# Last tile's pieces in three transfers with four summed by TensorE, and each group's first norm ahead of the rotation

### What is the reference?

```python
def reference(x, ctx_512, g_xattn, g_ffn, ...):
    x = x + tanh(g_xattn[0]) * _L0_xattn_ref(_layernorm(x), ctx_512, ...)
    x = x + tanh(g_ffn[0]) * _L0_ffn_ref(_layernorm(x), ...)
    return x

# attention: 16 heads
q_hk = (hidden_q @ Wq.T).reshape(Bv, Sv, H, K)
q_big = apply_rope(einsum('bshk,hkq->bshq', q_hk, w_kc_q))
...
attn = softmax(scores)
ctx_c = einsum('bhsl,bld->bhsd', attn, kv_r)
...
# experts
topv, topi = top_k(x @ gate_w.T, 8)
rw = softmax(topv)
out = sum over the 8 chosen experts of rw * ((silu(gate) * up) @ dp_w.T)
out = out + sigmoid(x @ sh_gate1_w.T) * sh_out
```

### What does the change do?

The norm of the first batch of each group moves from slot 2 to slot 1 and its transposes from slot 3 to slot 2. The first product of the last output pass waits for the ranks of batch 12 instead of for all of that batch's routing. In the last stage, the last tile's 8 pieces come in three transfers (4, 2 and 2 pieces); TensorE adds the first four to the bank that holds base and shared part, the vector engine sums the other four in three adds, and GpSimd has no part in the last tile.

```diff
--- before.py
+++ after.py
@@ -136,10 +136,10 @@
 def slots(g, i):
 
     at = START[LEFT[g]][i]
-    whole = {"turn": at + 3, "router": at + 4, "choose": at + 5, "rank": at + 7, "place": at + 8}
+    whole = {"turn": at + (3 if i else 2), "router": at + 4, "choose": at + 5, "rank": at + 7, "place": at + 8}
     if g:
         whole.update({f"scatter {k}": at + 9 + (k * 7 // 8 if i == 2 else k) for k in range(TOP)})
-    return {"stats": max(0, at - 2), "norm": max(2, at), **(whole if i < GB - LEFT[g] else {})}
+    return {"stats": max(0, at - 2), "norm": at if i else 1, **(whole if i < GB - LEFT[g] else {})}
 
 
 def between(g, slot):
@@ -498,6 +498,7 @@
         s_sh_tr, s_sh_out, s_sh_tanh, s_sh_wt, s_sh_v, s_sh_w = s_qp, s_qd, s_hk_hi, s_qd_hi, s_hk_lo, s_qd_lo
         s_p_pair, s_p_add, s_p_sum, s_base_in = s_radd, s_xlow, s_x2, s_zero
         s_p_out, p_out_from = s_x[:NC], 16 * B // NX
+        (s_end_four, s_end_pair, s_end_last), ended = s_x[NC:NC + 3], 16 * B // NX + 16
 
         def wait_attention_over(eng):
             eng.wait_ge(s_route, NR * B)
@@ -803,8 +804,13 @@
             def load_parts(i):
                 if i >= NC:
                     sp.wait_ge(s_p_pair, QC * NQ + i - NC + 1)
-                sp.dma_start(p_in[i % NC][:], parts[SPARE + i * P * KY:SPARE + (i + 1) * P * KY, :].rearrange("(p k) c -> p k c", k=KY))\
-                    .then_inc(s_p_in[i % NC], 16)
+                rows_in = parts[SPARE + i * P * KY:SPARE + (i + 1) * P * KY, :].rearrange("(p k) c -> p k c", k=KY)
+                if i < CT - 1:
+                    sp.dma_start(p_in[i % NC][:], rows_in).then_inc(s_p_in[i % NC], 16)
+                else:
+                    sp.dma_start(p_in[i % NC][:, 0:4, :], rows_in[:, 0:4, :]).then_inc(s_end_four, 16)
+                    sp.dma_start(p_in[i % NC][:, 4:6, :], rows_in[:, 4:6, :]).then_inc(s_end_pair, 16)
+                    sp.dma_start(p_in[i % NC][:, 6:8, :], rows_in[:, 6:8, :]).then_inc(s_end_last, 16)
 
             for i in range(NC):
                 load_parts(i)
@@ -990,7 +996,7 @@
                         pe.wait_ge(s_exp, RT * (batches[-1] + 1))
                 if p == NG and h == 0:
                     pe.wait_ge(s_exp, RT * B)
-                    pe.wait_ge(s_route, NR * (B - GB + 1))
+                    pe.wait_ge(s_route, NR * (B - GB) + R_RANKED)
                 if part != "first":
                     for step, b in beside(p, h):
                         finish(step, b)
@@ -1200,7 +1206,12 @@
                 if i >= 3:
                     pe.wait_ge(s_p_sum, B + i - 2)
                 pe.matmul(bank[5 + i % 3][:], sh_wt[i % 2][:], shared_out[:], start=True, stop=False)
-                pe.matmul(bank[5 + i % 3][:], ident[:], base_in[i][:], start=False, stop=True).then_inc(s_sh_out, 1)
+                m = pe.matmul(bank[5 + i % 3][:], ident[:], base_in[i][:], start=False, stop=i < CT - 1)
+                if i == CT - 1:
+                    pe.wait_ge(s_end_four, ended)
+                    for k in range(4):
+                        m = pe.matmul(bank[5 + i % 3][:], ident[:], p_in[i % NC][:, k, :], start=False, stop=k == 3)
+                m.then_inc(s_sh_out, 1)
 
             for i in range(CT + 2):
                 if i < CT:
@@ -1621,6 +1632,20 @@
                 dve.wait_ge(s_p_add, B + 2 * i + 1)
                 dve.tensor_tensor(k[:, 0:2, :], k[:, 0:2, :], k[:, 2:4, :], ALU.add).then_inc(s_p_add, 1)
 
+            def add_pair():
+                k = p_in[(CT - 1) % NC]
+                dve.wait_ge(s_end_pair, ended)
+                dve.tensor_tensor(k[:, 4, :], k[:, 4, :], k[:, 5, :], ALU.add).then_inc(s_p_add, 1)
+
+            def add_last():
+                i = CT - 1
+                k = p_in[i % NC]
+                dve.wait_ge(s_end_last, ended)
+                dve.tensor_tensor(k[:, 6, :], k[:, 6, :], k[:, 7, :], ALU.add).then_inc(s_p_add, 1)
+                dve.wait_ge(s_p_add, B + 2 * (i + 1))
+                dve.wait_ge(s_p_out[i % NC], p_out_from + 16 * (i // NC))
+                dve.tensor_tensor(p_sum[i % NC][:], k[:, 4, :], k[:, 6, :], ALU.add).then_inc(s_p_pair, 1)
+
             def add_base(i):
                 o = p_sum[i % NC]
                 dve.wait_ge(s_p_pair, QC * NQ + i + 1)
@@ -1631,10 +1656,14 @@
             dve.tensor_scalar(tanh_quarter[:], tanh_g[:, 1:2], 0.25, None, ALU.mult).then_inc(s_pad, 1)
             dve.wait_ge(s_pad, 6)
             for i in range(-AHEAD, CT + 1):
-                if 0 <= i < CT:
+                if 0 <= i < CT - 1:
                     add_six(i)
+                if i == CT - 1:
+                    add_pair()
                 if i + AHEAD < CT:
                     shared_product(i + AHEAD)
+                if i == CT:
+                    add_last()
                 if i >= 1:
                     add_base(i - 1)
 
@@ -2034,7 +2063,7 @@
 
             behind_loop(pool, body)
 
-            for i in range(CT):
+            for i in range(CT - 1):
                 k = p_in[i % NC]
                 pool.wait_ge(s_p_add, B + 2 * (i + 1))
                 if i >= NC:
```

### What did one profiled run look like?

The page is one execution under the profiler, slowest core; times in us unless marked ns, Lnnn a source line. Parts: engine busy times, 40 slices in busy tenths (PEclk is TensorE's granted clock), DMA queues, the critical chain, the costliest instruction groups (busy, mean ns, idle before and its releaser), DMA issues.

```text
span 1543.1 us, 25067 instructions
## 1 busy us (share of the span) xinstructions
PE 1419.2 (92%) x7674; PEld 1165.1 (76%) x7674; DVE 1147.3 (74%) x2601; ACT 672.1 (44%) x1558; POOL 783.3 (51%) x858
## 2 busy tenths in 40 slices
PE   6999899899999989999989999986399999989985
PEld 5767787777788777778877778864388999979742
DVE  5777783298987269989528988544488999979587
ACT  3332673011476011177301137431277777867521
POOL 4555673145775458877345786325344344334322
PEclk9999999999999999999999999998599999999998
DMA  7898896355697757830365763295899999999698
GB/s 238 298 313 314 274 286 193 112 167 188 215 307 219 265 162 246 253 122 8 104 217 191 243 216 113 86 341 180 239 331 327 332 357 366 373 339 338 206 429 344
DMA packets 164359, 380.10 MB, mean 246 GB/s; under 512 B 20200, under 2 KB 55682, under 8 KB 162434
## 3 DMA queue, kind: packets, MB, share of 16 engines
q1 hardware_dynamic: 136182, 286.33, 55.5%
q0 software_dynamic: 20608, 62.28, 11.8%
q10 hardware_dynamic: 7436, 29.88, 6.0%
HBM read 238.82 MB, written 139.59 MB: 245 GB/s over the span
## 4 chain that ended last, share of the span: by engine, by line
PE 71%; DVE 10%; DMA 9%; issue 5%; POOL 2%; ACT 2%; SPq 1%; POOLq 0%; another core or an unknown queue 0%; DVEq 0%; ACTq 0%
PE bank L822 18%; PE bank L824 17%; PE bank L823 17%; PE bank L926 8%; PE bank L955 4%; DMA p_in<-parts 3%; PE bank L1124 2%; DMA parts<-y_sb,to_row 1%; DMA w_ex<-in_w_ex 1%; PE bank L914 1%; PE bank L904 1%; DMA out<-p_sum 1%; DVE prob_t0l L1309 1%; POOL slot_rows L1962 1%; ACT prob L1705 1%
## 5 line engine op out<-in xcount | busy, mean ns | idle before, releaser
L1940 POOL TENSOR_TENSOR q_rope<-q_rope,q_sin 128x448 f32<-128x448 f32 x192 | 215.7, 1153 | 147.4 <-DVE q_sin L1274 146.8
L2020 POOL DMA_INDIRECT parts<-y_sb,to_row x140 | 138.3, 988 | 221.0 <-ACT y_sb L1846 191.4
L1946 POOL TENSOR_TENSOR prob<-prob,row_inv 128x375 f32<-128x375 f32 x219 | 176.8, 814 | 88.7 <-DVE row_inv L1296 86.5
L1962 POOL DMA_INDIRECT slot_rows<-rows,pos_i x112 | 109.7, 980 | 104.2 <-DVE count L1384 76.8
L1274 DVE TENSOR_TENSOR q_sin<-bank,sin_q 128x448 f32<-128x448 f32 (+1 forms) x256 | 158.5, 619 | 4.0
L926 PE MATMUL bank<-q_rope,m_w 128*128 128x448 f32 x384 | 155.7, 541 | 2.8 <-issue 1.8
L1288 DVE TENSOR_REDUCE row_max<-bank 128x1 f32<-128x375 f32 x224 | 118.9, 535 | 36.8 <-PE bank L824 36.4
L1705 ACT ACTIVATE prob<-bank,row_max 128x375 f32<-128x375 f32 x224 | 128.3, 573 | 9.1 <-DVE row_max L1288 9.1
L1846 ACT ACTIVATE y_sb<-bank,own 96x512 f32<-96x512 f32 (+4 forms) x140 | 90.9, 687 | 68.6 <-PE bank L824 62.0
L955 PE MATMUL bank<-ident,prob 128*125 128x128 f32 x672 | 113.6, 279 | 7.1 <-DVE prob_t0l L1309 3.6
L1270 DVE TENSOR_TENSOR q_rope<-bank,cos_q 128x448 f32<-128x448 f32 x192 | 118.3, 616 | 0.0
(11 more groups left out here) (364 smaller groups left out, 4399.1 us busy)
## 6 DMA issues: line engine op xcount, KB each, us to landing
w_ex<-in_w_ex SPq DMA_DIRECT2D x64, 768.0 KB
slot_rows<-blank SPq DMA_DIRECT2D x64, 612.0 KB
p_in<-parts SPq DMA_DIRECT2D x14, 2048.0 KB, 16.9
m_w<-m_dram SPq DMA_DIRECT2D x48, 192.0 KB
x_g<-slot_rows ACTq DMA_DIRECT2D x16, 476.0 KB
wq_s0h<-wq_dram SPq DMA_DIRECT2D x24, 256.0 KB
wq_s0l<-wq_dram SPq DMA_DIRECT2D x24, 256.0 KB
wq_s1h<-wq_dram SPq DMA_DIRECT2D x24, 256.0 KB
```

Of the source, the lines that this page charges most:

```text
L1940: pool.tensor_tensor(o[:, c, :], o[:, c, :], q_sin[:, c, :], ALU.add).then_inc(s_radd, 1)
L1946: pool.tensor_tensor(prob[i][:], prob[i][:], row_inv[:, i:i + 1].to_broadcast([P, L]), ALU.mult)\
L1962: pool.indirect_dma_start(slot_rows, bass.IndirectOffsetOnAxis(ap=pos_i[i][:, k:k + 1], axis=0), rows[i][:], None).then_inc(s_slots[i], 16)
L2020: pool.indirect_dma_start(parts, bass.IndirectOffsetOnAxis(ap=to_row[x % NROW][0:size, t:t + 1], axis=0), y_sb[x % NY][t][0:size, :], None)\
```

### What were the times without the change?

| | before |
|---|---|
| time, median of 3 runs | 1543.54 us (1543.45 to 1543.58) |
| time of the profiled execution, its span | 1545.0 us, 1543.1 us |
| TensorE busy, vector engine busy, GpSimd busy | 1419.2, 1147.3, 783.3 us |
| TensorE's wait for the norm at the start of group 1, group 2, group 3 | 4.2, 4.2, 4.2 us |
| mean granted clock of TensorE, 292 to 302 us | 1.00 |
| mean granted clock of TensorE, 302 to 308 us | 0.72 |
| mean granted clock of TensorE, 308 to 318 us | 1.00 |
| vector engine busy, 318 to 338 us | 18.29 of 20 us |
| mean granted clock of TensorE, 1530 to 1543.1 us | 0.63 |
| transfer rate, 1515 to 1530 us | 424 GB/s |

### Faster or slower?

Run time went down by 1.6%.

The kernel after takes 1519.25 us (median of 4 runs, 1517.49 to 1520.05), the kernel before, measured beside it, 1543.56 us (1543.45 to 1544.13): ratio 0.984, 95% interval 0.9823 to 0.9857. That is 24.3 us less. Of 21 later runs of the kernel before, 14 took 1539.6 to 1542.7 us and 7 took 1545.6 to 1546.9; against their median, 1541.6 us, it is 22.4 us less.

The account below looks back on a forecast made before the run. In each of three places TensorE or the vector engine was taken as last to be waited for. Gains of 15, 1.5 and 2 us sum to 18.5, less 1 us for later waits: 1526 us, range 1521 to 1533.

Parts of the forecast that it names:

- the lower clock behind the wait for the norm: After the idle stretch at a group's start: granted clock falls, mean 0.72 from 302 to 308 us, costing about 1.0 us.
- The starts: Start of groups 1, 2 and 3: TensorE's wait for the norm should vanish; about 5 us a group, 15 us in all.
- The late wait: TensorE's 3.2 us wait for the count, released by the ranks instead; next transposes hang on the vector engine: 1.5 us gained.
- The end: Last tile: 4.9 us of sums before the base's add become two adds of about 0.65 us after the landing; 2 us taken.
- the risk: Last tile: TensorE's four new products, from about 1532 us at the low clock, could end as late as 1539.
- what might come back in later waits: Waits after the changed places: 1 us of the 18.5 us gain was deducted as returning there.

### Why the prediction missed

The forecast was 1526 us, 1521 to 1533; measured were 1519.25. The direction and the places of the gain were right, the range was not: 17.5 us were forecast, 24.3 came. The step that failed is the price of the lower clock behind the wait for the norm, put at about 1.0 us a group; by the traces it was 1.7, 2.6 and 2.9 us.

The main cause of the result: TensorE no longer stops at the start of groups 1, 2 and 3 for a norm that the vector engine did only behind a whole head's rotation. With the norm moved alone the kernel took 1522.67 us against 1541.6, 18.9 us less, and in the traces the three starts (TensorE's work from head 1 to head 4 of a group) became 5.9, 6.8 and 7.0 us shorter, 19.7 us together.

- The starts, said to bring about 5 us each, 15 in all: the wait of 4.2 us for the norm, and 1.0 us for the lower clock behind it. The mechanism held: the waits vanished at all three, and at group 1 the norm ended at 299.1 us, before TensorE was ready for it at 299.6. The clock's 1.0 us was mis-sized. At group 1 the granted clock averaged 0.72 over the 6 us from 302 to 308, a loss of 6 x 0.28 = 1.7 us, which the forecast's own row already gave; and the low stretch of groups 2 and 3 was not priced: 0.72 over 12 us, 3.4 us each, of which 0.8 and 0.5 us fell into the wait and cost nothing. That makes 1.7 + 2.6 + 2.9 = 7.2 us beside 3 x 4.17 = 12.5 us of waits, and the sum is the measured 19.7. With the norm left late and TensorE kept busy through the three waits by products that nobody reads, the clock stayed at full and the starts became 6.4 us shorter.
- By the Trainium skill, "TensorE: Matmul & The Clock Gate", section "HAM oscillation — how this bites in real kernels", the penalty is the throttled time multiplied by one less the ratio of 1.2 to 2.4 GHz, so half of it. The traces agree: the windows before give 7.2 us by that rule, the part inside the waits left out, and the kernel with the norm moved gained 7.2 us beyond its waits.
- The late wait, 3.2 us ahead of the last output pass, was said to bring 1.5 us once TensorE waits for the ranks only, since the next transposes hang on the same vector engine. With this part alone the kernel took 2.8 us less, and its stretch became 2.1 us shorter: the wait fell from 3.2 to 1.0 us and nearly nothing of that came back. The term was a little too small. The traces of before and after differ by 6.9 us there, but 4.2 us of that are a second stop in the one execution of the kernel before, absent from three others with the same wait: the norm alone, the last tile alone, the filled waits.
- The end, the last tile's sums in smaller pieces, was said to bring 2 us, with TensorE's four products as the risk. With this part alone the kernel took 1.8 us less (0.2 to 4.9 by the interval), and its last two tiles 1.6 us less, 2.4 in the full change. The size was right, and so was the risk: the products ended last, the final add waited 0.7 us for them in the full change, and 1.5 us with this part alone, where more of them ran at the lower clock.
- One microsecond was taken off for what might come back in later waits. Nothing did: the 226 us between one start and the next were the same before and after within 0.1 us, both times, since head 2's projection on TensorE covers the rotation's delay, about half a microsecond. Single executions of other kernels differ by more there: between the starts of groups 2 and 3 the one with the norm alone took 227.8 us and the one with the last tile alone 229.6, against 226.3; the cause is not shown.

With the parts as measured in the traces, 19.7 for the starts, 2.1 for the late wait and 2.4 for the last two tiles make 24.2 us, beside the 24.3 us of the timing. Of the 6.8 us that the forecast lacked, the starts are 4.7, what was taken off for later waits 1.0, the late wait 0.6 and the end 0.4.

### What carries over to other kernels?

Price a wait of TensorE at each place by the wait and the granted clock behind it, in windows that reach to where the clock is back at full: here waits of 4.2 us cost 5.9 to 7.0 us. Look at every instance of a repeated wait, not at the first alone. In a fixed order on a busy engine, a short step that another engine waits for belongs ahead of a long one that nobody needs yet, above all where the engine has a gap anyhow; and before a piece of a difference between two traces is given to the change, look whether other executions of the same code show it.

### What did the hardware show that was not expected?

The low stretch behind the same 4.2 us wait is not of fixed length. At group 1 the clock read 0.50 from 303.6 to 307.0 us in the kernel before, but from 302.3 to 309.2 in the one with the last tile's part alone; at group 3 it was the other way, 6.8 us in the kernel before and 3.4 us in the other. So group 1's start took 24.9 us in two executions and 25.5 in a third, group 3's 25.95, 25.66 and 24.71. With the waits filled all three starts took 23.40 us, and with the norm moved 19.0, 19.0 and 18.9. The starts were steady where TensorE never stopped; whole runs were not for that reason (1530.6 to 1537.6 us with the waits filled).

Products put into a wait did not always hold the clock. At the starts, with TensorE busy up to them, nine products of 256 columns took 4.05 us and the clock stayed at 1.00. At the late place TensorE was busy for 1.13 of the 2.40 us ahead of them; the clock was still at 1.00 as they began, fell 0.6 us later, and six took 4.51 us. At the pace of the nine they would have taken 2.7 us, an estimate from 4.05 x 6 / 9.
